# Graph attention in one layer: x, WqT and Wk in one array of 128 rows of 24 KB

## What was changed

The array of x and WqT had the form (4, 128, 1024): slice c was one contiguous stretch of 512 KB, of which each partition took 4 KB. Wk was an array of its own, with 256 KB of contiguous rows for each part. Now one array `head` of 128 rows of 24 KB (3 MB) holds for each partition its 4 KB of each of the four slices, one after the other, and then its 2 KB of each of the four parts of Wk. A slice is read as 128 pieces of 4 KB (or 2 KB) at a stride of 24 KB. What lands in the core's memory, and the order of the transfers, is as before. Wk becomes part of each core's own array.

```diff
-def gnn_attention(nc, xw, x, adj, Wk, Wv, WmT, keyT, value, biases, bm, ident_in, out):
+def gnn_attention(nc, head, x, adj, Wv, WmT, keyT, value, biases, bm, ident_in, out):
     x_t = x.rearrange("(g p) d -> p g d", p=P)
+    xw = head[:, 0:C * (ROWS + D)].rearrange("p (c w) -> p c w", c=C)
+    wk = head[:, C * (ROWS + D):].rearrange("p (c w) -> p c w", c=C)
...
-            sp.dma_start(xt_s[:, 0], xw[0][:, 0:ROWS]).then_inc(xt0_in, 16)
-            sp.dma_start(wq_s[:, 0], xw[0][:, ROWS:]).then_inc(wq0_in, 16)
+            sp.dma_start(xt_s[:, 0], xw[:, 0, 0:ROWS]).then_inc(xt0_in, 16)
+            sp.dma_start(wq_s[:, 0], xw[:, 0, ROWS:]).then_inc(wq0_in, 16)
             for c in range(1, C):
-                sp.dma_start(xw_s[:, c], xw[c]).then_inc(xw_in[c - 1], 16)
+                sp.dma_start(xw_s[:, c], xw[:, c]).then_inc(xw_in[c - 1], 16)
             sp.dma_start(bias_c[:], biases).then_inc(bias_in, 16)
             for c in range(C):
-                sp.dma_start(wk_s[:, c], Wk[c * P:(c + 1) * P]).then_inc(wk_in[c], 16)
+                sp.dma_start(wk_s[:, c], wk[:, c]).then_inc(wk_in[c], 16)
...
     WqT = np.asarray(L0_gnn_Wq).T.reshape(C, P, D)
+    Wk = np.asarray(L0_gnn_Wk).reshape(C, P, D).transpose(1, 0, 2).reshape(P, C * D)
     shared = {
-        "Wk": np.ascontiguousarray(L0_gnn_Wk),
...
         own = {
-            "xw": np.ascontiguousarray(np.concatenate([xT[core], WqT], axis=2)), "x": np.ascontiguousarray(x[rows]),
+            "head": np.concatenate([np.concatenate([xT[core], WqT], axis=2).transpose(1, 0, 2).reshape(P, -1), Wk],
+                                   axis=1), "x": np.ascontiguousarray(x[rows]),
```

More of the change, by code:

```diff
@@ L796 @@
     out = nc.dram_tensor("out_rows", (ROWS, D), F32, kind="ExternalOutput").ap()
-    gnn_attention(nc, args["xw"], args["x"], args["adj"], args["Wk"], args["Wv"], args["WmT"],
+    gnn_attention(nc, args["head"], args["x"], args["adj"], args["Wv"], args["WmT"],
                   args["keyT"], args["value"], args["biases"], args["bm"], args["ident"], out)
```

## What the kernel has to compute

```python
# x [4096, 512], adj [4096, 4096] of 0 and 1, key and value [4096, 512], weights [512, 512]
q = x @ Wq.T + bq
k = key @ Wk.T + bk
v = value @ Wv.T + bv
scores = einsum('nd,md->nm', q, k) / 4096 ** 0.5
adj_scores = scores * adj
adj_scores = where(abs(adj_scores) < 1e-05, -1e9, adj_scores)
prob = softmax(adj_scores, axis=-1)
att = einsum('nm,md->nd', prob, v) @ Wm.T + bm
out = layernorm(x + att)
```

## Baseline

| what | value |
|---|---|
| median of 3 runs | 234.2 us (233.36 to 236.89) |
| the profiled execution's own time | 233.42 us |
| its span, slowest core (core 1) | 231.6 us |
| spans of all cores | 230.3 to 231.6 us |
| granted TensorE clock | 0.995 to 1.000 |
| TensorE matmul, busy | 224.5 us (97%) |
| VectorE, ScalarE, GpSimd busy | 192.3, 117.3, 14.5 us |
| bytes moved on a core | 32.74 MB, mean 141 GB/s |

### Its profile

One profiled execution on the slowest core, in us unless ns is written; L12 is line 12 of the kernel. 1 busy time (PEld: TensorE's weight loads), 2 busy tenths in 40 slices (PEclk: granted clock), 3 DMA queues, 4 the chain that ended last, 5 costly groups with the idle time before them and its releaser, 6 DMA issues.

```text
span 231.6 us, 2565 instructions; the slowest of 8 cores (230.3 to 231.6 us)
## 1 busy us (share of the span) xinstructions
PE 224.5 (97%) x1004; PEld 186.8 (81%) x1004; DVE 192.3 (83%) x212; ACT 117.3 (51%) x131; POOL 14.5 (6%) x15
## 2 busy tenths in 40 slices
PE   8799999999999999999999999999999999999991
PEld 8588888888888888888888888888888888888881
DVE  1769989798089999999898999998999999843764
ACT  3239596653155775673322955555555566310321
POOL 0001400000000000000000004200000000005032
PEclk9999999999999999999999999999999999999999
DMA  6999985003999674774600845145150000000013
GB/s 126 292 329 274 353 270 183 1 3 119 260 323 310 260 293 136 296 203 162 181 0 1 249 122 175 18 163 139 46 181 0 0 3 0 0 0 0 3 60 121
DMA packets 10429, 32.74 MB, mean 141 GB/s; under 512 B 817, under 2 KB 1201, under 8 KB 8370
## 3 DMA queue, kind: packets, MB, share of 16 engines
q1 hardware_dynamic: 10274, 32.45, 44.4%
q10 hardware_dynamic: 144, 0.13, 0.2%
HBM read 31.53 MB, written 1.05 MB: 141 GB/s over the span
## 4 chain that ended last, share of the span: by engine, by line
PE 93%; DMA 3%; DVE 1%; issue 1%; POOL 0%; POOLq 0%; SPq 0%; DVEq 0%
PE bank L258 30%; PE bank L256 30%; PE bank L257 30%; DMA xw_s<-xw_in 3%; PE bank L277 1%; PE bank L281 1%; PE bank L285 1%; DVE y L730 0%; DVE stats L737 0%; POOLq L85 0%; POOL rs L506 0%; DVE wq_h L530 0%; PE bank L338 0%; PE bank L332 0%; DVE y L757 0%
## 5 line engine op out<-in xcount | busy, mean ns | idle before, releaser
L256 PE MATMUL bank<-qp_h,hi 128*128 128x512 f32 x128 | 49.8, 389 | 0.0
L257 PE MATMUL bank<-qp_l,hi 128*128 128x512 f32 x128 | 49.8, 389 | 0.0
L258 PE MATMUL bank<-qp_h,lo 128*128 128x512 f32 x128 | 49.8, 389 | 0.0
L256 PE MATMUL bank<-p_h,hi 128*128 128x512 f32 x128 | 49.8, 389 | 0.0
L257 PE MATMUL bank<-p_l,hi 128*128 128x512 f32 x128 | 49.8, 389 | 0.0
L258 PE MATMUL bank<-p_h,lo 128*128 128x512 f32 x128 | 49.8, 389 | 0.0
L519 DVE TENSOR_TENSOR lo<-raw,hi 128x1024 fp32r<-128x1024 f32 x34 | 41.2, 1217 | 0.1
L385 ACT ACTIVATE hi<-raw 128x1024 fp32r<-128x1024 f32 x34 | 35.2, 1045 | 6.5 <-DMA raw<-keyT_in 6.5
L458 ACT ACTIVATE p_h<-t_s 128x1024 fp32r<-128x1024 f32 (+1 forms) x17 | 17.2, 1009 | 32.8 <-PE bank L258 32.8
L442 ACT ACTIVATE mag<-t_s 128x1024 f32<-128x1024 f32 (+1 forms) x17 | 17.2, 1011 | 32.6 <-DVE t_s L588 32.6
L588 DVE TENSOR_TENSOR t_s<-bank,adj_s 128x1024 f32<-128x1024 f32 (+1 forms) x17 | 19.7, 1159 | 10.9 <-DMA adj_s<-adj_in 7.8
(11 more groups left out here) (94 smaller groups left out, 241.6 us busy)
## 6 DMA issues: line engine op xcount, KB each, us to landing
raw<-keyT_in SPq DMA_DIRECT2D x8, 1024.0 KB, 10.4
adj_s<-adj_in SPq DMA_DIRECT2D x8, 1024.0 KB, 8.9
raw<-value_in SPq DMA_DIRECT2D x8, 1024.0 KB, 6.9
xw_s<-xw_in SPq DMA_DIRECT2D x3, 512.0 KB, 8.1
wk_s<-Wk_in SPq DMA_DIRECT2D x4, 256.0 KB, 8.8
raw<-WmT_in SPq DMA_DIRECT2D x1, 1024.0 KB, 16.6
raw<-Wv_in SPq DMA_DIRECT2D x1, 1024.0 KB, 7.9
y<-x_in SPq DMA_DIRECT2D x1, 1024.0 KB, 7.6
```

The costliest lines, as they stand in the source:

```text
L256: pe.matmul(dst, ah, bh, start=start, stop=False, skip_group_check=True)
L257: pe.matmul(dst, ah, bl, start=False, stop=False, skip_group_check=True)
L258: return pe.matmul(dst, al, bh, start=False, stop=stop, skip_group_check=True)
```

## Expected

TensorE was taken to bound the kernel. The first slice's later landing, 0 to 0.3 us, was the whole sum on 234.2 us, giving a forecast of 234.3 us, range 232.4 to 237.3 us.

## Measured

Run time went up by 0.81%.

The change takes 236.04 us (median of 20 executions, 234.01 to 238.49). Against the kernel before it is slower: ratio 1.0081, 95% interval [1.0052, 1.0111], about 1.9 us. In this first measurement that matters: the plain median of the 20 executions of the kernel before is 236.84 us, and ten of them took 236.76 to 238.55 us, longer than the median of the change; the times of their single cores are not known, so why is open.

A forecast was written before the change was run, and what follows sets the result against it.

The forecast's parts named there:

- TensorE bounds the kernel, so only a later start or a new gap costs time.: Slowest core: 5.91 us of loading, then matmuls almost without a gap; only a later start or new gap costs time.
- The first slice moves by about 0.3 us at most, the rate stays within 10%.: Load of the first slice of x and WqT: same rate within 10%, landing moved by about 0.3 us at most.
- the granted clock of 1.000: TensorE's clock on the slowest core, taken as 1.000, so no time was put down for a slower clock.
- Later slices could come 1.5 us later at no cost.: Slices after the first arrive in 1.78 and 1.20 us, one slice's matmuls take 2.84 us; about 1.5 us of slack.
- The stride may put rows on a part of the memory's width and halve the rate.: Start loads, slower case: 3 MB at about 300 GB/s, 10 us more, about 242 us; slower by over 2% 0.10.
- If the first landing is late because the reads sit close together, spreading gives back up to 3.2 us.: First WqT half, faster case: 5.91 us to land against 2.7 us; gain 1.4%, 231 us; faster by over 2% 0.03.

## Afterwards

### Why the prediction was wrong

**The main cause.** At the stride of 24 KB the first slice of WqT lands late on one core or another; TensorE, whose warm-up matmuls are over, then stands idle so long that its clock falls from 2.4 to 1.2 GHz; and the time is that of the slowest of eight cores. The forecast, 234.3 us, was in effect no change (0 to 0.3 us); the measured 236.04 us lies within the stated range of 232.4 to 237.3 us, but the loss of 0.8%, 1.9 us, was in no term of its sum. In the profile of the change the slowest core could start on that slice at 8.34 us (the slowest of the kernel before: 7.10 us). It lost 1.24 us by the later start and 1.3 us by the clock, which is the 2.6 us by which it ended later. With only that first slice at the stride and all else contiguous, the kernel took 1.0137 times as long as before [1.0094, 1.0180]; the full change took 1.0111 on the same chip and 1.0081 when first measured. The first slice is not all of it: with only it made contiguous again, the kernel still took 1.0060 times as long [1.0029, 1.0092].

**"TensorE bounds the kernel, so only a later start or a new gap costs time."** Right that the loss is made at the start: the slowest core's TensorE waits once, for the first slice, and the delay at the first score matmul (2.5 us) is that of the end (2.6 us). But half of it was neither a later start nor a gap: 1.3 us went into the same matmuls at a lower clock.

**"The first slice moves by about 0.3 us at most, the rate stays within 10%."** This is the step that failed. The time at which VectorE could start on the first slice of WqT moved by 0.4 us in the mean of the cores, but by 1.2 us on the latest of the eight; in a second profile of the change, on another chip, by 1.0 and 1.7 us. The rate over the first 16 us did stay within 10% (242 GB/s before, 244 and 236 GB/s with the change), but not in the first 4 us, in which the first slice is read: 141 GB/s before, 125 and 116 GB/s with the change, 11 to 18% less. I reasoned from one core's landing as if it were fixed; it scatters between the cores (4.36 to 7.10 us before, 4.59 to 8.34 us after), and the largest of eight is what counts.

**Left out: the clock.** The prediction took the granted clock of 1.000 as given. Before the change the slowest core's gap of 1.45 us left the clock at 1.00; with the change 3.27 us brought it to 0.50. A core whose clock falls so pays about double: 1.3 us beside a landing 1.24 us later, and 2.3 us on the slowest core of the run with only the first slice at the stride (a gap of 4.3 us). With four more warm-up matmuls ahead of the wait, 1 of 72 cores had a mean clock under 0.9925 instead of 25 of 152, and the slowest core took 232.4 us (median) for 234.1 us. But the median core took 231.7 us for 231.4 us, and the time was still 1.0065 times that of the kernel before [1.0043, 1.0088], which overlaps the change's 1.0081; so what the clock costs is read from the profiles, and no ratio shows it by itself.

**"Later slices could come 1.5 us later at no cost."** Right on the slowest core of the change, wrong in general. That slack exists only where TensorE starts late. On a core that starts early it waits for slice 1 instead, and in the kernel before three cores already did, for 0.7 to 0.9 us; the prediction looked at the slowest core alone. With slice 0 alone made contiguous again, every core could start on it by 5.35 us, and yet the kernel took 1.0060 times as long as before: the two slowest cores of its profile waited about 2 us for slice 1, and their clock fell behind that wait.

**"The stride may put rows on a part of the memory's width and halve the rate."** The direction was right and the size far off. From 7 to 12 us the cores read 298 GB/s before, 279 GB/s with the change and 257 GB/s at a stride of 128 KB, a loss of 7 and 14%, not of half. Nothing like the forecast 10 us more followed, and the keys and the adjacency left TensorE no new wait on the slowest core. With the same 3 MB in one array but each slice contiguous, the rate was 298 GB/s again and the kernel took 1.0032 times as long as before, so it is the stride that slows the reads in these stretches. The Trainium skill's page "DMA: Bandwidth & Descriptors", section "Latency and other measured facts", says that a row pitch at a large power of two lowers the rate: 207 GB/s at 512 KiB and 103 at 4 MiB, against 214 with the 4 MiB rows padded by 4 KiB. The run at 128 KB agrees in direction but lost more (14%) than the page has at 512 KiB, and 24 KB, no power of two, lost 7% in the same stretch; no run here had a pitch as large as the page's, and for these pitches the measurement decides.

**"If the first landing is late because the reads sit close together, spreading gives back up to 3.2 us."** Not at 24 KB, where the first slice came later (mean 5.75 and 6.37 us for 5.36 us). At 128 KB it came earlier (4.78 us), but so it did with slice 0 packed again (4.90 us), and neither kernel was faster.

**What stays open.** Why the stride of 24 KB delays the first reads is not settled. It is no simple matter of more stride: at 128 KB the first slice landed earliest of all and only the later ones suffered. Nor is it a loss of rate over the whole start: by 16 us the change had moved as many bytes as the kernel before (244 for 242 GB/s), with its slices later among them. In the second profile of the change the late cores were those of even number (VectorE's start on the first slice of WqT at 7.00, 7.20, 7.73 and 8.80 us, the odd ones 4.91 to 5.19 us), which looks like one core of a pair served ahead of the other, but the other profiles show no such clean order. Nor is it explained why one array with contiguous slices still costs 0.3%.

### What to carry to other kernels

Where many cores run the same start, take the first landing from all of them and work with the latest: here it moved by 1.2 us while the mean moved by 0.4 us, and the slowest core is the time. A late first transfer can be paid twice if TensorE's warm-up ends well before it: once as the wait (3.27 us here), once as a clock of 0.50 behind it; so look at the gaps ahead of the first real matmuls on every core. Give the transfer that gates the start a run of its own before its layout is changed: pieces of 2 KB at a stride of 24 KB, for it alone, cost 1.4% of the kernel's time.

### What was not expected of the hardware

A transfer of 128 pieces of 2 KB landed up to 3.9 us apart on two cores of the same execution (VectorE could start on it at 4.91 and 8.80 us); packed, in the kernel before, up to 2.7 us apart (4.36 and 7.10 us). Pieces of 2 and 4 KB at a stride of 24 KB, against the same pieces packed, cost 11 to 18% of the rate in the first 4 us and 7% from 7 to 12 us, and all or most of it came back from 4 to 7 and from 12 to 16 us (244 and 236 GB/s for 242 over the 16 us), while a stride of 128 KB cost 1% in the first 4 us (139 for 141 GB/s) and 14% from 7 to 12 us. A gap of 2.0 us between two bursts of matmuls was followed by a clock of 0.50, and gaps of 1.45 us were not.
